# A decoder layer's seam between cross attention and experts: one bias sum, three scatters and one weight split in another order

### Which function is being tuned?

```python
x = x + _L0_attn_ref(_layernorm(x), ...)      # block-wise attention, 16 heads
x = x + _L0_xattn_ref(_layernorm(x), ctx, ...)  # cross attention, its output layer-normed, * ln_scale + ln_bias
x = x + _L0_ffn_ref(_layernorm(x), ...)       # mixture of 8 experts
```

```python
probs = jax.nn.softmax(x @ Wr + br)
gate, idx = max(probs), argmax(probs)
pos = cumsum(one_hot(idx), axis=0) * one_hot(idx)
h = relu(einsum('ecd,edf->ecf', expert_in, W1) + b1[:, None, :])
eo = einsum('ecf,efd->ecd', h, W2) + b2[:, None, :]
out = einsum('ecd,nec->nd', eo, combine)
```

### Which lines change?

GpSimd: the bias of the last tile is summed before the scatters of the group before, not behind them and two powers. The three scatters of the last group's first batch are issued together, and the power for the last tile's norm comes behind all three, not behind the first. VectorE: the logits of tile 29 come before the first low part of the last tile's attention output. TensorE: one filler matmul is added behind the last tile's logits. Experts: ScalarE makes the high part of expert 1's first weights behind chunk 3 of expert 0, not behind chunk 1, and VectorE makes the low part behind expert 0's second output block, not before the first.

```diff
@@ -1512,11 +1512,15 @@
+        def add_bias(n):
+            hold(pool, xr_loaded[n % (2 * G)], 16 * (n // (2 * G) + 1))
+            pool.tensor_tensor(row(n), row(n), lnb_b[:, :], ALU.add).then_inc(s["xr_biased"], 1)
+
-        def scatter(r, begin=0, end=G):
+        def scatter(r):
...
@@ -1530,16 +1534,17 @@
                 hold(pool, s["s_done"], NS * (NT - 1))
                 pool.iota(numbers_i[:, :], pattern=[[1, CAP]], base=-T, channel_multiplier=0)\
                     .then_inc(s["numbered"], 1)
+                add_bias(n)
                 scatter(i - 1)
                 power("w", n)
                 power("y", n - 1)
-            elif n == NT:
+                return
+            if n == NT:
                 power("y", n - 1)
-                scatter(LAST - 1, 0, 1)
+                scatter(LAST - 1)
                 power("w", n)
-                scatter(LAST - 1, 1)
                 return
...
             if tiled(n):
-                hold(pool, xr_loaded[n % (2 * G)], 16 * (n // (2 * G) + 1))
-                pool.tensor_tensor(row(n), row(n), lnb_b[:, :], ALU.add).then_inc(s["xr_biased"], 1)
-            if not deferred(i, t) and n != NT - 1 and tiled(n - 1):
+                add_bias(n)
+            if not deferred(i, t) and tiled(n - 1):
                 power("w", n)
@@ -2196,8 +2200,8 @@
             if n == NT - 1:
                 add_residual(n - 1)
+                logits(n - 2)
                 ot_copy(n, 0)
-                logits(n - 2)
                 ot_copy(n, 1)
                 return
@@ -2385,6 +2389,7 @@
                 turn_y(n - 1)
                 logits(n - 1)
+                warm(1)
                 count_last()
                 warm(1)
                 first_turns()
@@ -2562,6 +2567,10 @@
+    def opens(e):
+
+        return isinstance(e, int) and e == 0
...
@@ -2673,11 +2682,11 @@
-                if c == 1 and more:
-                    weights(e + 1, 1 - par, 0)
-                if isinstance(e, int) and e == 0 and c >= 2:
+                if opens(e) and c >= 2:
                     first_bias(2 * c - 4)
                     first_bias(2 * c - 3)
+                if c == (3 if opens(e) else 1) and more:
+                    weights(e + 1, 1 - par, 0)
             if more:
                 scale_bias(e + 1, 1 - par)
@@ -2737,17 +2746,19 @@
-            if isinstance(e, int) and e == 0:
+            if opens(e):
                 for k in range(G):
                     dve.wait_ge(late["first_rows"][k], 32)
                 tail(e, par)
-            if more:
+            elif more:
                 weights(e + 1, 1 - par, 0)
             for k in range(G):
                 finish(e, par, k)
                 if more:
                     for n in ((0, 1), (2,), (3,), ())[k]:
                         xt_copy(e + 1, n)
+                if k == 1 and opens(e):
+                    weights(e + 1, 1 - par, 0)
```

More of the change, by code:

```diff
@@ L1513, in power @@
                 .then_inc(ln[kind]["rstd"], 1)
-        def scatter(r, begin=0, end=G):
+        def add_bias(n):
+            hold(pool, xr_loaded[n % (2 * G)], 16 * (n // (2 * G) + 1))
+            pool.tensor_tensor(row(n), row(n), lnb_b[:, :], ALU.add).then_inc(s["xr_biased"], 1)
+        def scatter(r):
             first, c = BATCHES[r]
             hold(pool, s["routed"], r + 1)
-            for m in range(first + begin, first + min(end, c)):
+            for m in range(first, first + c):
                 pool.indirect_dma_start(out=slots_dram, out_offset=bass.IndirectOffsetOnAxis(
@@ L1535, in step @@
                 power("y", n - 1)
-            elif n == NT:
+                return
+            if n == NT:
                 power("y", n - 1)
-                scatter(LAST - 1, 0, 1)
+                scatter(LAST - 1)
                 power("w", n)
-                scatter(LAST - 1, 1)
                 return
-            elif tiled(n - 2):
+            if tiled(n - 2):
                 power("y", n - 1)
@@ L2578, in load @@
                                  w[1, :, :].rearrange("(k p) n -> p k n", p=P)).then_inc(s[f"w_loaded{m}"], 16)
-            elif not (isinstance(e, int) and e == 0):
+            elif not opens(e):
                 need(sp, s["based"], G * (e - 1))
@@ L2779, in work @@
             need(pe, s["x_low"], G * e)
-            for c in range(2 if isinstance(e, int) and e == 0 else 0, KD):
+            for c in range(2 if opens(e) else 0, KD):
                 need(pe, s["h_relu"], KD * e + c - 1)
```

### Where does the old version spend its time?

One profiled execution on the slowest core, in us unless ns is written; L12 is line 12 of the kernel. 1 busy time (PEld: TensorE's weight loads), 2 busy tenths in 40 slices (PEclk: granted clock), 3 DMA queues, 4 the chain that ended last, 5 costly groups with the idle time before them and its releaser, 6 DMA issues.

```text
span 1343.3 us, 31478 instructions
## 1 busy us (share of the span) xinstructions
PE 1296.2 (96%) x12295; PEld 1058.9 (79%) x12295; DVE 941.3 (70%) x1877; ACT 665.0 (50%) x1843; POOL 415.3 (31%) x477
## 2 busy tenths in 40 slices
PE   7999899999999999999999999999999997899998
PEld 7988677777777778888888888888888875788886
DVE  6549678887786666777677777777766786556663
ACT  4447333433333655545545555564555652565552
POOL 3213445445432021222232131311312232546453
PEclk8999999999999999999999999999999998899999
DMA  8962242222322201103021020110203113554530
GB/s 258 320 222 63 61 146 86 84 89 92 108 89 103 71 9 41 56 17 103 9 72 49 17 103 17 71 48 17 72 17 111 41 46 115 197 190 175 165 112 22
DMA packets 69232, 123.74 MB, mean 92 GB/s; under 512 B 12313, under 2 KB 20529, under 8 KB 69090
## 3 DMA queue, kind: packets, MB, share of 16 engines
q1 hardware_dynamic: 60770, 98.17, 22.0%
q0 software_dynamic: 8320, 23.62, 5.2%
HBM read 83.19 MB, written 42.07 MB: 93 GB/s over the span
## 4 chain that ended last, share of the span: by engine, by line
PE 82%; DVE 9%; ACT 3%; issue 2%; DMA 2%; POOL 1%; SPq 0%; DVEq 0%; POOLq 0%
PE bank L70 19%; PE bank L72 17%; PE bank L71 17%; PE bank L2247 6%; PE bank L2235 5%; PE bank L2268 4%; PE bank L2373 2%; PE bank L2260 2%; PE bank L1232 2%; PE bank L1262 2%; PE bank L1206 1%; PE bank L2762 1%; ACT b_prob L1572 1%; PE bank L2319 1%; PE bank L2308 1%
## 5 line engine op out<-in xcount | busy, mean ns | idle before, releaser
L1572 ACT ACTIVATE b_prob<-bank,b_neg_top 128x155 f32<-128x155 f32 x496 | 187.7, 406 | 119.4 <-DVE b_neg_top L1772 111.5
L70 PE MATMUL bank<-turned_h,big_h 128*128 128x512 f32 x320 | 130.6, 408 | 1.5 <-DVE turned_l L2026 0.8
L72 PE MATMUL bank<-turned_h,big_l 128*128 128x512 f32 x320 | 125.5, 392 | 0.0
L71 PE MATMUL bank<-turned_l,big_h 128*128 128x512 f32 x320 | 124.9, 390 | 0.0
L70 PE MATMUL bank<-b_wo_h,b_ot_h 128*128 128x512 f32 x256 | 113.1, 442 | 0.0
L2235 PEld LDWEIGHTS bank<-ident,b_prob 128*128 128x128 f32 x640 | 93.5, 191 | 24.7 <-DVE b_pt L1789 8.7
L1772 DVE TENSOR_REDUCE b_neg_top<-bank 128x6 f32<-128x930 f32 (+1 forms) x93 | 94.4, 1015 | 26.4 <-PE bank L2247 26.2
L2235 PE MATMUL bank<-ident,b_prob 128*128 128x128 f32 x640 | 103.3, 284 | 5.6 <-DVE b_pt L1789 4.8
L1572 ACT ACTIVATION_READ_ACCUMULATOR b_prob<-bank,b_neg_top 128x1 f32 x496 | 101.8, 205 | 0.0
L72 PE MATMUL bank<-b_wo_h,b_ot_l 128*128 128x512 f32 x256 | 101.6, 397 | 0.0
L1783 DVE TENSOR_TENSOR b_prob<-b_prob,b_recip 128x930 f32<-128x930 f32 (+1 forms) x93 | 98.7, 1061 | 3.2
(11 more groups left out here) (345 smaller groups left out, 3379.4 us busy)
## 6 DMA issues: line engine op xcount, KB each, us to landing
wide<-in_L_ffn_W_dram SPq DMA_DIRECT2D x16, 1024.0 KB, 5.4
slot_rows<-empty_row SPq DMA_DIRECT2D x8, 1032.0 KB, 13.6
a_xr<-in_x_dram SPq DMA_DIRECT2D x32, 256.0 KB, 2.7
x_scratch<-a_xr SPq DMA_DIRECT2D x32, 256.0 KB, 2.1
tiles<-x_scratch SPq DMA_DIRECT2D x32, 256.0 KB, 3.9
rows<-x_scratch SPq DMA_DIRECT2D x32, 256.0 KB, 3.3
out_dram<-rows SPq DMA_DIRECT2D x32, 256.0 KB, 2.0
rows<-slot_rows SPq DMA_DIRECT2D x7, 1032.0 KB, 8.5
```

The source lines that it names most:

```text
L70: pe.matmul(out, lh, rh, start=first, stop=False)
L71: pe.matmul(out, lh, rl, start=False, stop=False)
L72: return pe.matmul(out, ll, rh, start=False, stop=last)
L1572: last = act.activation(prob[:, n % 2, j, h:h + 2 * L2 - 1:2], s_banks[:, h, o:o + L2], ACT.Exp, bias=neg_top[:, n % 2, h, j:j + 1], accum ...
```

### How fast was the old version?

| | |
|---|---|
| time, median of 3 runs | 1343.13 us (1341.25 to 1345.81) |
| the profiled execution: time, span | 1345.04 us, 1343.3 us |
| mean granted TensorE clock | 0.988 |
| TensorE matmuls busy | 1296.2 us (96%) |
| VectorE, ScalarE, GpSimd busy | 941.3, 665.0, 415.3 us |
| chain that ended last | PE 82%, DVE 9%, ACT 3%, issue 2%, DMA 2%, POOL 1% |
| GpSimd's power for the attention output's norm | x32, mean 906 ns |

### What was predicted before the run?

Between about 1095 and 1170 us TensorE was taken to wait for other engines, dense again from expert 1. Terms -2.0 + 1.2 - 4.2 = -5.0 us gave 1338.1 us, range 1334.5 to 1341.8.

### Did it help?

The changed kernel takes 1337.65 us (median of 6 runs, 1334.24 to 1338.31) where the kernel before takes 1342.87 us in the same comparison (6 runs, 1341.25 to 1345.81): 5.2 us saved. The profiled execution's span is 1336.2 us with a mean granted clock of 0.992.

What follows compares the result with a forecast made beforehand.

Steps and rivals of the forecast that it cites:

- the earlier bias sum: Last tile's bias on GpSimd: summed earlier, VectorE's residual add gives back 1.4 us; with the clock, 2.0 us gained.
- the deferred power: Power behind three scatters: last residual add begins 2.2 us later, filler may return about 1 us; net loss 1.2 us.
- the split behind expert 0's chunks: Expert 0: 6.4 us of waits and low clock go, new waits of about 1.8 and 0.4 us come; 4.2 us gained.
- a shorter idle may keep the clock up: TensorE's wait ahead of the last tile: less idle may avoid slow transposes (1.09 us), counted within the bias's 2.0 us.

### Why the prediction came out as it did

The forecast was 5.0 us saved, from three terms: 2.0 us from the earlier bias sum, 1.2 us lost to the deferred power, 4.2 us from the split behind expert 0's chunks. Measured were 5.2 us by the medians (1342.87 to 1337.65 us; ratio of the means 0.9955, [0.9939, 0.9970]). The sum came out, but not term by term.

**The main cause is where ScalarE makes the high part of expert 1's first weights.** Before, it stood in its queue ahead of chunks 2 and 3 of expert 0, waited 3.33 us for the weights' DMA and copied for 1.92 us; TensorE then waited 1.80 and 2.13 us for the chunks' low parts, and the granted clock of the output was 0.82 and then 0.60. Behind chunk 3 the copy found its weights landed, TensorE's waits were 0.49 and 1.00 us, and the clock stayed at 1.00. From expert 0's first matmul to expert 1's first it went from 30.90 to 25.86 us. With this part alone the kernel took 1337.61 us against 1342.12 before (0.9961, [0.9949, 0.9974]) and the same stretch was 25.89 us; with only ScalarE's half of the split, and VectorE's order as before, it was 26.15 us. So the cause is ScalarE's order, and it is shown.

**The size of that term was 0.8 us too small.** It said that 6.4 us of waiting and low clock go (3.9 of waits, 2.5 of clock) and 2.2 us of new waits come: 1.8 for the turned rows of expert 1 and 0.4 at its start. Of waits 2.44 us went (3.93 to 1.49), which leaves 2.6 us of the 5.04 for the time at the low clock, as foreseen. It is the new waits that were smaller: 1.00 us for the turned rows and none at expert 1's start, but 0.49 us for chunk 3, which the sum did not have. The 2.6 us don't say what the clock alone is worth, though. With everything but the split changed, the clock held under the old order, and the stretch was 28.89 us with waits of 0.83, 2.13 and 1.27 us; the last of these had been hidden in the slow time before. So the new order was worth 3.0 us where the clock held and 5.0 where it had fallen. Of the 2.0 us between, 0.97 are a first wait of 0.83 us and not 1.80, and about 1 us is the clock (an estimate from these rows).

**The step that failed is "a shorter idle may keep the clock up", and with it the 2.0 us for the bias.** The mechanism ahead of it was right as far as the add goes. GpSimd's sum of 1.25 us no longer lies on VectorE's residual add, which went from 2.21 to 0.75 us, and TensorE took up tile 30 2.07 us earlier. Of these the bias alone gives 1.5 us (7.20 to 5.73 us after tile 29's transposes). The other 0.6 are a part of the change that the sum put at nothing: VectorE reads tile 29's logits before the last tile's low part, and TensorE's transposes of tile 30 begin 0.1 us behind those logits in the kernel before, with the bias alone and with the whole change, and not right behind the add. The Trainium skill, page "SBUF — State Buffer", section "SBUF: two separate sides", says that a VectorE operation with two inputs in SBUF and a GpSimd operation that reads SBUF lock each other out of one shared port pair; the trace of the kernel before agrees with it for the sum, as the slow add, begun at 1107.93 us ahead of the sum, ended only 0.56 us after the sum's end at 1109.58. For GpSimd's power of 0.54 us it shows nothing of the kind: in the changed kernel the add began 0.12 us behind that power, ran beside it and took 0.75 us. But TensorE gave it all back: 1.8 us on, the clock fell with matmuls of 0.63 us for 0.40, and the last projection ended 16.11 us after tile 29's transposes, 16.08 before. With the bias alone moved the kernel took 1341.45 us against 1342.12 (0.9991, [0.9975, 1.0007]) and the projection ended at 16.27 us. Nor does this fall come each time: of six profiled executions with the early bias it came in three (projection at 16.09 to 16.27 us) and stayed out in three (12.94 to 12.96). So at the end of the projection this term gained about nothing, or 3.1 us, by execution; one profiled execution of each kernel doesn't say how often. And the 3.1 us didn't reach expert 0 where the power was deferred (35.84 and 35.88 us, 35.31 before), only where it was put back (32.05).

**The deferred power cost 0.7 us at expert 0's start, not 1.2.** The mechanism is as foreseen: the last residual add came 1.6 us later against tile 29's transposes (2.2 foreseen). The last scatter was issued 1.5 us earlier (19.17 us after them, 20.69 before; 0.9 foreseen), but the reload of the slots, which waits for the last tile's store too, began only 0.4 us earlier (23.77, 24.15 before), and the load of expert 1's weights behind it no earlier (36.23, 36.27 before). The added filler matmul didn't run at the high clock (2.06 us for its two instructions, where 1.10 is the time at the high one), but the clock came back within the gathering matmuls, whose last four took 1.25 us and not 1.91. Putting the power back behind the first scatter brought expert 0's start from 19.92 to 19.11 us behind the end of the projection. In the executions in which the clock held in the projection the deferral cost 3.8 us: with the power deferred expert 0 started at 35.84 and 35.88 us, and with it put back at 32.05. There TensorE waited 3.53 us for the last residual add and came back at the low clock (1.11 us for four transposes), where with the power put back it waited 1.32 us and took 0.65.

**The parts don't add.** Everything but the split took 1339.53 us against 1342.12 (0.9982, [0.9966, 0.9998]), though it starts expert 0 0.76 us later. With the old order ScalarE waits for a DMA, and that wait shrank from 3.33 to 2.35 us for the later start; and the clock held in that trace. Behind the new order nothing waits for the DMA, and the first half costs what it costs: expert 1 starts 0.62 us later with the whole change than with the split alone. The terms were summed as if they were independent.

That the sum came out is in part luck: it had 2.0 us too much gain from the bias, against 0.5 us too much cost for the power and 0.8 us too little gain from the split. From tile 29's transposes to expert 1 the traces have 4.3 us saved (66.21 to 61.89); that lies within the interval of the times, 4.0 to 8.2 us.

What stays open: what decides whether the clock falls in the last projection. The filler in the 0.55 us of idle ahead of it held the clock in its one trace, but so did two kernels without that filler. And whether putting the power back makes the kernel faster: its trace starts expert 1 at 57.94 us and not 61.89, but 3.1 us of that are the clock of one execution, and its time of 1337.42 us against 1342.12 (0.9960, [0.9945, 0.9974]) is that of the whole change.

### What carries over to other kernels?

An operation that waits for a DMA belongs behind all work in its engine's queue that doesn't need it: here 3.33 us of waiting and a copy of 1.92 us on ScalarE cost TensorE 5.0 us, 2.4 of them idle and 2.6 lost at the low clock. Count time won on an engine whose clock can fall as won only at the next point where that engine is waited for, and look at the granted clock of the stretch behind it. And test parts of a change apart: an old wait on a DMA hides what lies ahead of it, so parts may look better alone than together. Last, look at every operation that a wait needs, and not only at the one that the profile names: here moving a read of eight columns ahead of a low part started TensorE 0.6 us earlier.

### What did the runs show of the hardware?

The granted clock fell within dense work: in the changed kernel TensorE stood only 0.55 us, ran at 0.40 us a matmul for 1.8 us, and then at 0.63 us up to 8.5 us after the idle. Programs with the same TensorE instructions up to that point, and the same idle of 0.55 or 0.56 us, showed both this and a projection at the high clock throughout. After a wait of 2.13 us the first matmul took 0.79 us in one kernel and 0.50 in another; the wait ahead of it had been 1.80 us in the first and 0.83 in the second. The Trainium skill, page "TensorE: Matmul & The Clock Gate", section "HAM oscillation — how this bites in real kernels", tells of a kernel whose waits between bursts return TensorE to the low clock, so that each burst starts slow. The waits of 2.53 us (1.09 us for four transposes) and 3.53 us (1.11 us) agree. That of 2.80 us in the changed kernel does not quite: the transposes behind it took 0.66 us, at the high clock, and only the filler 2.3 us later was slow (2.06 us). The fall behind 0.55 us of idle is another matter, and what brought it no run here shows.
